# First weights and key pages of a stage fetched during the stage before, and the new keys of a sequence multiplied at once

## The edit

Three things are moved to the stage before the one that uses them: the first two weight groups of a projection (loaded by SyncE and split by GpSimd in the routed stage and in the first output stage), the key pages of the first sequence (fetched in the last group of the projection, into a buffer that also serves as the raw weight buffer), and the first two heads of output weights (in the attention stage). In attention, the probabilities of the 32 new keys go to a separate tile of 4 x 32 columns. They are turned by one transpose per sequence, spread into a block-diagonal tile by VectorE, and multiplied by the new values of all four heads in one product of 512 columns that adds to the sequence's output bank; the output is copied once per sequence. The new values are stored with one row per sequence, head and token. One mask buffer is left. The diff, cut to its core:

```diff
@@ -830,7 +839,11 @@
...
                         .then_inc(x3_out[s], 16)
-            peeled(sp, TILES // 2, body)
+            load_first(sp, 0)
+            body(0, True)
+            load_first(sp, 1)
+            with sp.Fori(1, TILES // 2) as it:
+                body(it, False)
             for s in S2:
@@ -848,7 +861,11 @@
...
                     pool.tensor_tensor(x2b[:, s], x2[:, s], bb2[:], ALU.add).then_inc(x2b_ready, 1)
-            peeled(pool, TILES // 2, body)
+            body(0, True)
+            split_first(pool, 0)
+            with pool.Fori(1, TILES // 2) as it:
+                body(it, False)
+            split_first(pool, 1)
@@ -1173,7 +1190,27 @@
...
-HH = HK // 2
+def first_weights(k, hh):
+    wraw_in = [k.sem(f"first_in{c}_{hh}") for c in range(KC)]
+    high, low = k.sem(f"first_high{hh}"), k.sem(f"first_low{hh}")
+    def load(sp, g):
+        for c in range(KC):
+            if g:
+                sp.wait_ge(low, c + 1)
+            sp.dma_start(k.wraw[:, c, :], k.dram["wqkv"][hh, g, :, c, :]).then_inc(wraw_in[c], 16)
+    def split(pool, g):
+        for c in range(KC):
+            pool.wait_ge(wraw_in[c], 16 * g + 16)
+            pool.tensor_copy(k.wh[:, g, c, :], k.wraw[:, c, :]).then_inc(high, 1)
+            pool.wait_ge(high, g * KC + c + 1)
+            pool.tensor_tensor(k.wl[:, g, c, :], k.wraw[:, c, :], k.wh[:, g, c, :].bitcast(F32), ALU.subtract).then_inc(low, 1)
+    return load, split
@@ -1183,10 +1220,8 @@
...
     tab = sb(f"rtab{hh}", [P, 4, TILES, HD])
-    wraw = sb(f"wraw{hh}", [P, KC, W4])
-    wh = sb(f"wh{hh}", [P, 2, KC, W4], F32R)
-    wl = sb(f"wl{hh}", [P, 2, KC, W4], F32R)
-    sq = sb(f"sq{hh}", [P, HH, HD])
+    wraw, wh, wl = k.wraw, k.wh, k.wl
+    sq = k.kq0[:, (NPP + 1) * HH:, :].rearrange("p (h g) t -> p h (g t)", h=HH)
     ss = sb(f"ss{hh}", [P, 2, HH])
@@ -1202,26 +1237,31 @@
...
     v_out = [n("v_out_a"), n("v_out_b")]
+    k.k_in0, k.kg_in0 = k.lasting_sem(f"k_in_a{hh}"), k.lasting_sem(f"kg_in_a{hh}")
+    kidx_ready = n("kidx_ready")
     GROUPS = 2 + HH
     wsrc = dram["wqkv"]
-    vdst = dram["vnew"].rearrange("h (t p) d -> h t p d", p=P)[hh]
+    vdst = dram["vnew"].rearrange("c (b h n) d -> c b n h d", h=HH, n=NS)[hh]
...
             for c in range(KC):
-                sp.dma_start(wraw[:, c, :], wsrc[hh, 0, :, c, :]).then_inc(wraw_in[c], 16)
+                sp.dma_start(wraw[:, c, :], wsrc[hh, 2, :, c, :]).then_inc(wraw_in[c], 16)
             sp.dma_start(tab[:].rearrange("p j t d -> p (j t d)"), dram["ropetab"]).then_inc(tab_in, 16)
-            for j in range(1, GROUPS):
+            for t in range(TILES):
+                sp.wait_ge(v_kept, t + 1)
+                for b in range(BPT):
+                    sp.dma_start(vdst[t * BPT + b], vs[b * NS:(b + 1) * NS, t % 2, :].rearrange("p (h d) -> p h d", h=HH))\
+                        .then_inc(v_out[t % 2], 16)
+            for j in range(3, GROUPS):
                 for c in range(KC):
-                    sp.wait_ge(wlow, (j - 1) * KC + c + 1)
+                    sp.wait_ge(wlow, (j - 3) * KC + c + 1)
                     sp.dma_start(wraw[:, c, :], wsrc[hh, j, :, c, :]).then_inc(wraw_in[c], 16)
-                if j == 1:
-                    for t in range(TILES):
-                        sp.wait_ge(v_kept, t + 1)
-                        sp.dma_start(vdst[t], vs[:, t % 2, :]).then_inc(v_out[t % 2], 16)
+            sp.wait_ge(wlow, (GROUPS - 2) * KC)
+            load_pages(k, sp, hh, 0, k.kq0, k.k_in0)
             for o in v_out:
-                sp.wait_ge(o, 16 * TILES // 2)
+                sp.wait_ge(o, 16 * BPT * TILES // 2)
@@ -1229,8 +1269,8 @@
...
                 for c in range(KC):
-                    if t == 0:
-                        pe.wait_ge(wlow, g * KC + c + 1)
+                    if t == 0 and (not isinstance(g, int) or g >= 2):
+                        pe.wait_ge(wlow, (g - 2) * KC + c + 1)
                     for x, w in ((k.x3h, wh), (k.x3h, wl), (k.x3l, wh)):
@@ -1274,18 +1314,15 @@
...
-                act.wait_ge(wraw_in[c], g * 16 + 16)
-                if c == 0 and (not isinstance(g, int) or g >= 2):
+                act.wait_ge(wraw_in[c], (g - 2) * 16 + 16)
+                if c == 0:
                     act.wait_ge(proj_done, (g - 1) * TILES)
...
-            for g in range(2):
-                for c in range(KC):
-                    cast(g, c)
             for t in range(TILES):
...
                 if t >= 2:
-                    act.wait_ge(v_out[t % 2], 16 * (t // 2))
+                    act.wait_ge(v_out[t % 2], 16 * BPT * (t // 2))
                 act.copy(vs[:, t % 2, :], pq[:, t % 4, :]).then_inc(v_kept, 1)
@@ -1366,18 +1400,37 @@
...
         def _(pool):
-            def rotated(j):
+            def rotated(j, last):
                 for t in range(TILES):
...
                     for o in range(2):
-                        last = pool.tensor_tensor(cos_part[:, :, o], cos_part[:, :, o], sin_part[:, :, 1 - o], ALU.add)
-                    last.then_inc(sum_ready, 1)
-            with pool.Fori(0, 1 + HH) as j:
-                rotated(j)
+                        half = pool.tensor_tensor(cos_part[:, :, o], cos_part[:, :, o], sin_part[:, :, 1 - o], ALU.add)
+                    half.then_inc(sum_ready, 1)
+                    if last and t == 0:
+                        pool.tensor_copy(k.kidx[:, 0, :], k.kpage[:, 0:PG]).then_inc(kidx_ready, 1)
+                        pool.wait_ge(kidx_ready, 1)
+                        pool.wait_ge(wlow, (GROUPS - 2) * KC)
+                    if last and t < PG:
+                        pool.indirect_dma_start(k.kq0[:, t * HH:(t + 1) * HH, :].rearrange("p h t -> p (h t)"), None,
+                                                dram[f"kpages{hh}"].rearrange("r d c -> (r d) c"),
+                                                bass.IndirectOffsetOnAxis(k.kidx[:, 0, t:t + 1], 0)).then_inc(k.kg_in0, 16)
+            with pool.Fori(0, HH) as j:
+                rotated(j, False)
+            rotated(HH, True)
     k.end_phase(ctx)
...
+def load_pages(k, eng, hh, b, kq, done):
+    _, pages = k.nc.values_load_multi_w_load_instructions(
+        k.table[0:1, bass.ds(b * NPP + PG, NPP - PG)], engines=[mybir.EngineType.SP], min_val=0, max_val=PAGES - 1,
+        skip_runtime_bounds_check_because="the table is clamped to the pages on the chip")
+    for j, page in enumerate(pages, PG):
+        eng.dma_start(kq[:, j * HH:(j + 1) * HH, :],
+                      k.dram[f"kpages{hh}"][bass.ds(page, 1)].rearrange("o p (h t) -> (o p) h t", h=HH)).then_inc(done, 16)
@@ -1390,27 +1443,32 @@
...
     WIDE = 2 * CA
-    kidx = sb("kidx", [P, 2, PG], I32)
+    kidx = k.kidx
     vidx = sb("vidx", [P, 2, VC], I32)
-    kqb = sb("kqb", [P, 2, SLOTS * HH + HH * G, PS])
-    kb = kqb[:, :, 0:SLOTS * HH, :].rearrange("p s (j h) t -> p s j h t", h=HH)
-    qb = kqb[:, :, SLOTS * HH:, :]
-    vb = sb("vb", [P, 2, VC + 1, HH * HD])
-    mask = sb("mask", [P, 2, WIDE])
+    kq = [k.kq0, sb("kq1_", [P, SLOTS * HH + HH * G, PS])]
+    kb = [x[:, 0:SLOTS * HH, :].rearrange("p (j h) t -> p j h t", h=HH) for x in kq]
+    qb = [x[:, SLOTS * HH:, :] for x in kq]
+    vb = sb("vb", [P, 2, VC, HH * HD])
+    vn = sb("vn", [P, 2, HD])
+    fresh = sb("fresh", [P, 2, HH, NS])
+    fT = sb("fT", [P, HH, P])
+    mask = sb("mask", [P, WIDE])
     sm = sb("smin", [P, 2, WIDE])
...
     rv = sb("rv", [P, 2])
-    pT = sb("pT", [P, 2, VC * P + P])
+    pT = sb("pT", [P, 2, VC * P])
     sps = ctx.enter_context(nc.psum_tensor(f"sps{hh}", [P, 2, 2, 512], F32))
...
     ops = ctx.enter_context(nc.psum_tensor(f"ops{hh}", [P, 2, 512], F32))
-    mask_ready, vidx_ready, kq_ready, pad_ready = (
-        n(x) for x in ("mask_ready", "vidx_ready", "kq_ready", "pad_ready"))
+    mask_ready, vidx_ready, kq_ready, fT_done, fT_kept, fresh_done = (
+        n(x) for x in ("mask_ready", "vidx_ready", "kq_ready", "fT_done", "fT_kept", "fresh_done"))
     blank_done = n("blank_done")
-    k_in = [n("k_in_a"), n("k_in_b")]
-    kg_in = [n("kg_in_a"), n("kg_in_b")]
+    k_in = [k.k_in0, n("k_in_b")]
+    kg_in = [k.kg_in0, n("kg_in_b")]
+    wo_raw = k.kq0[:, 0:2 * D // PS, :].rearrange("p (h j) t -> p h (j t)", h=2)
+    wo_in, wo_high, wo_low = n("first_wo_in"), n("first_wo_high"), n("first_wo_low")
     v_in = [n("v_in_a"), n("v_in_b")]
@@ -1438,13 +1488,14 @@
...
                         sp.wait_ge(qk_done, (b - 1) * HH)
-                    load_pages(sp, b, s)
-                    if first:
-                        sp.wait_ge(blank_done, 1)
-                    else:
-                        sp.wait_ge(pv_done, (b - 1) * HH)
-                    sp.dma_start(vb[0:NS, s, VC, :], vnew[bass.ds(b * NS, NS), :]).then_inc(vn_in[s], 16)
+                    if not (first and s == 0):
+                        load_pages(k, sp, hh, b, kq[s], k_in[s])
+                    if not first:
+                        sp.wait_ge(fresh_done, b - 1)
```

(211 more changed lines are left out.)

## The computation

```python
q = einsum('bsd,ed->bse', x, Wq).reshape(bsz, seqlen, 32, 128)   # Wk, Wv likewise, with 8 heads
q, k = _rope(_rmsnorm(q, q_norm_w), pos), _rope(_rmsnorm(k, k_norm_w), pos)
kc = k_cache[block_table].reshape(bsz, 512, 8, 128)              # 16 pages of 32 keys per sequence
vc = v_cache[block_table].reshape(bsz, 512, 8, 128)
k_all, v_all = concatenate([kc, k], axis=1), concatenate([vc, v], axis=1)
scores = einsum('bqhd,bkhd->bhqk', q, repeat(k_all, 4, axis=2)) * SCALE
probs = softmax(where(valid, scores, -1e30))
o = einsum('bhqk,bkhd->bqhd', probs, repeat(v_all, 4, axis=2)).reshape(bsz, seqlen, 4096)
return einsum('bse,de->bsd', o, Wo)
```

## Baseline

| what | value |
|---|---|
| time, median of 3 runs | 1646.32 us (1645.96 to 1647.97) |
| the profiled execution | 1651.85 us, span 1650.1 us |
| TensorE busy | 1483.8 us, 90% of the span |
| VectorE, ScalarE, GpSimd busy | 992.0, 672.6, 742.5 us |
| mean granted clock of TensorE | 0.959 of full |
| DMA | 200.88 MB, mean 122 GB/s |

### One profiled run, no edit

The page is one execution under the profiler, slowest core; times in us unless marked ns, Lnnn a source line. Parts: engine busy times, 40 slices in busy tenths (PEclk is TensorE's granted clock), DMA queues, the critical chain, the costliest instruction groups (busy, mean ns, idle before and its releaser), DMA issues. The chain is left out here.

```text
span 1650.1 us, 31796 instructions
## 1 busy us (share of the span) xinstructions
PE 1483.8 (90%) x8887; PEld 1275.0 (77%) x8887; DVE 992.0 (60%) x2475; ACT 672.6 (41%) x1822; POOL 742.5 (45%) x836
## 2 busy tenths in 40 slices
PE   0679979799959999999899899969999999899898
PEld 0668757588849998998788688758998998788787
DVE  8634466287637776777634288647777777545453
ACT  1010123276635555555411366535555555322311
POOL 7822121066656666666300066556666667200300
PEclk9879979999979999999999999979999999999899
DMA  3540020420047776767411410057777777511201
GB/s 108 182 164 1 0 89 26 166 76 28 0 133 207 206 206 203 206 205 204 130 44 39 177 53 26 0 151 206 208 207 202 208 208 204 162 44 35 90 26 38
DMA packets 177447, 200.88 MB, mean 122 GB/s; under 512 B 25747, under 2 KB 133427, under 8 KB 176116
## 3 DMA queue, kind: packets, MB, share of 16 engines
q1 hardware_dynamic: 150372, 118.30, 23.3%
q0 software_dynamic: 27024, 81.95, 17.2%
HBM read 189.59 MB, written 10.57 MB: 121 GB/s over the span
## 5 line engine op out<-in xcount | busy, mean ns | idle before, releaser
L1512 PE MATMUL ops<-pT,vb 128*128 128x128 f32 x2560 | 327.4, 275 | 0.0
L1512 PEld LDWEIGHTS ops<-pT,vb 128*128 128x128 f32 x2560 | 305.8, 192 | 3.1
L1544 ACT COPY pT<-tps 128x640 f32<-128x640 f32 x256 | 177.2, 692 | 307.0 <-PE tps L1500 306.0
L1470 POOL DMA_INDIRECT vb<-in_vrows,vidx x256 | 244.6, 955 | 127.2 <-issue 77.2
L1593 DVE CUSTOM_DVE_ANT_0 smin<-sps,mask 128x576 f32<-128x576 f32 x256 | 194.0, 758 | 161.2 <-PE sps L1489 151.2
L1375 POOL TENSOR_TENSOR qc<-qc,qs 128x256 f32<-128x256 f32 x160 | 158.8, 1013 | 283.8 <-DVE qs L1355 283.7
L1465 POOL DMA_INDIRECT kqb<-in_kpages,kidx x192 | 185.1, 964 | 98.7 <-POOL kidx L1458 51.4
L1555 ACT ACTIVATE pm<-smin,low 128x544 f32<-128x544 f32 x256 | 192.3, 751 | 31.6 <-DVE low L1593 31.0
L1487 PE MATMUL sps<-kqb 128*128 128x288 f32 x512 | 171.9, 418 | 32.3 <-DMA kqb<-in_kpages 25.9
L1235 PE MATMUL pq<-wh,x3h 128*128 128x512 f32 x384 | 158.6, 413 | 14.0 <-DVE wl L1327 14.0
L1499 PE MATMUL tps<-cst,pm 128*128 128x128 f32 x1024 | 153.9, 273 | 1.3 <-DVE pm L1607 1.3
(11 more groups left out here) (325 smaller groups left out, 2576.6 us busy)
## 6 DMA issues: line engine op xcount, KB each, us to landing
kqb<-in_kpages SPq DMA_DIRECT2D x832, 64.0 KB
wraw<-in_wqkv SPq DMA_DIRECT2D x48, 256.0 KB, 3.4
toep<-scratch_kpad SPq DMA_DIRECT2D x16, 512.0 KB, 4.5
worw<-in_wo SPq DMA_DIRECT2D x32, 256.0 KB, 2.6
rtab<-scratch_ropetab SPq DMA_DIRECT2D x2, 2048.0 KB, 11.0
scratch_vnew<-qc SPq DMA_DIRECT2D x16, 256.0 KB, 2.0
vb<-in_vrows,vidx POOLq DMA_INDIRECT x256
vb<-scratch_vnew SPq DMA_DIRECT2D x64, 64.0 KB
```

The lines of the kernel that those rows point to most:

```text
L1470: pool.indirect_dma_start(vb[:, s, c, :], None, vrows, bass.IndirectOffsetOnAxis(vidx[:, s, c:c + 1], 0)).then_inc(v_in[s], 16)
L1512: last = pe.matmul(ops[:, us, 0:P], vb[:, s, c, h * HD:(h + 1) * HD], pT[:, us, c * P:(c + 1) * P], start=(c == 0), stop=(c == VC))
L1544: act.copy(pT[:, us, :], tps[:].rearrange("p j n -> p (j n)")[:, 0:(VC + 1) * P]).then_inc(pT_kept, 1)
```

## On the chip

New time over old: 0.9844, so faster.

The changed kernel takes 1620.8 us in the median (1613.8 to 1621.8), the kernel before 1646.1 us: 25.4 us less, a ratio of 0.9844, 95% interval 0.9821 to 0.9866. The forecast was 1607 us, 39 less, with a range from 1590 to 1624 us. The profiled execution took 1613.8 us and is the lowest of the four; its span is 38.1 us under that of the one before, of which 4.0 us lie ahead of the first matmul, in code that the change does not touch.

What follows compares the result with a forecast made beforehand. The prediction took TensorE to set the time, with waits at stage starts. Savings of 10 (split weights), 21 (pages), 1 (output weights, net of drain) and 7 us (steady attention) made 39, thus 1607 us, range 1590 to 1624 us.

Steps and rivals of the forecast that it cites:

- 21 us of the waits for pages go: At the two long attention starts, first pages fetched a stage early remove 21 of TensorE's 25.9 us of key-page waits.
- 10 us of the waits for weights go: At stage starts, weights loaded a stage early remove 10 of TensorE's 14.0 us of split-weight waits; the barriers stay.
- 32 us for the stage starts: Saving at stage starts: 10 us split weights, 21 us key pages, 1 us net for output weights after the longer drain.
- 7 of the 20 us that the per-sequence product saves: Steady attention: 0.3 us less in each of 64 sequences makes 20 us, of which 7 count because the page loop isn't shortened.
- the loop in which pages are fetched: Steady attention: SyncE issues pages for 6.54 us and comes round every 10.33 us, leaving 1.6 us after the last issue.
- took VectorE's new work for hidden: Steady attention: VectorE's fresh-key work replaces four copies and was claimed to be hidden; no separate time was given.
- One product of 512 columns costs 0.9 us, so 0.3 us less a sequence: Steady attention: dropping 3 transposes and 8 matmuls saves 1.2 us; the 512-column product adds 0.9 us, so 0.3 us less.
- The way in which it could have ended slower: Steady attention: closer coupling of page issue, scores and product costs 48 us against 32 saved, giving 1662 us; slower: chance 0.03.

## Review

### Why the prediction was right in direction, and 14 us too hopeful

**The main cause of the gain.** The loads moved ahead of the stage starts. With them alone, and attention as before, the kernel took 1627.1 us against 1646.5: 19.4 of the 25.4 us. In the changed kernel, TensorE's way from the last projection matmul to the first scores fell from 21.6 and 21.1 us to 10.3 and 10.3 us; the wait for split weights of 14.0 us became 4.3 us at the barrier.

**21 us of the waits for pages go.** Right as read at the gap (22.1 us in the traces), but it was not all kept. The pages of the second sequence are still begun in the stage itself, 1.2 us after the first scores, and take 6.9 us to issue; TensorE waits for them, 1.7 us in the changed kernel and up to 4.3 us with the moved loads alone, where the attention stages were 0.9 and 1.6 us longer than before. And the first scores now run 2.5 and 1.6 us longer at half the granted clock, as the start was moved forward and TensorE stands idle before it all the same. The forecast took the start of the first sequence for the start of the stage, and had no term for the clock.

**10 us of the waits for weights go.** The waits fell by 9.7 us, but the time by less: between the first matmul of all and the first projection matmul 3.1 us (in other executions with the loads moved from 4.7 less to 0.1 more), between the first output stage and the second projection 4.5 us, and the first projection itself was 2.6 us longer. In the changed kernel a projection matmul of 512 columns starts every 233 ns instead of 227 (48 of the first group in 11.20 and 10.88 us). Part of that is the place of the weights, 32 bytes off a multiple of 64: with two pads that move them, 48 took 10.99 and 10.88 us in the first group of the two halves, but in the later groups of the second half 12.88 us, against 12.93 without pads and 12.72 before. The second projection wasn't longer, as it no longer begins at half the granted clock, under which 4.3 us of its matmuls had lain before. The forecast had neither term.

**The starts summed.** The forecast had 32 us for the stage starts, and 19.4 us were measured with the moved loads alone (12 to 26 us by its interval). This is the larger part of the 14 us that are missing. In the traces the same stretches give more, 23 us between the two spans, so a few of the missing us lie in the spread of single executions.

**7 of the 20 us that the per-sequence product saves are seen.** The size agrees, but isn't firmly measured: the changed kernel is 6.3 us under the one with the moved loads alone, about -1 to 14 us by the intervals, and in the traces most of the difference lies in the first two sequences of a stage and only about 3 us in steady attention. That the number came near is in part luck, as the reason was half right. It named the loop in which pages are fetched (with a round of 10.33 us, read at one turn, where the mean of the kernel before was 10.57 and 10.59 us), and **took VectorE's new work for hidden; that step failed.** With the 13 page transfers of a sequence replaced by one from fixed pages the time did not move (1620.7 us) and the steady period stayed at 10.4 us, with 58 waits for VectorE instead of 35; with one mask of 128x512 per sequence taken from VectorE the time fell by 8.8 us (2 to 16) and the waits for pages rose from 6.2 to 17.9 us; with both changes it fell by 25.8 us, to 1595.0 us. The changed kernel has two limits at 10.35 to 10.43 us a sequence, and TensorE's own work, 9.97 us, is seen only when both are gone. VectorE's mean load was no warning (75% busy in steady attention). The timeline points at the order at the seam between two sequences: the product of 0.86 us keeps TensorE from the next scores, VectorE stands idle for 1.6 us, and then the output copy (0.6 us) and the next mask (0.9 us to the next scores' reduction) follow each other while TensorE needs the probabilities of the last unit. Four copies of 0.29 us had been spread over four units before.

**One product of 512 columns costs 0.9 us, so 0.3 us less a sequence.** Right: 0.86 us. And the saving is 0.36 us, read where the limits don't bind: a sequence takes 10.33 us in the kernel before with its page transfers made one, and 9.97 us in the changed kernel with one transfer and no mask.

**The way in which it could have ended slower** (a closer coupling that costs 0.75 us more in each sequence) did not come: the mean period fell by 0.17 and 0.12 us, of which 0.12 and 0.07 us came with the moved loads alone. The kernel before was already a little above TensorE's own work: with its 13 page transfers made one, the median period went from 10.42 to 10.33 us. The time fell by 8.7 us, but in the trace 7.9 us of that lie in the gaps before the first scores.

**Not settled:** why GpSimd stands still for 1.8 to 2.1 us at two places of each attention stage, which in every trace makes a sequence in the middle longer; what holds the rate of the later projection groups; and how the 19.4 us of the starts split between the weights and the pages in time.

### What to carry to other kernels

When work leaves the engine that is busy all the time, ask for each loop around it (transfers into a buffer, the chain through the other engines) how long its own round is; the new period is the longest of them. If two are equal, relaxing one shows little (0.1 and 8.8 us here, 25.8 us with both): take away both together before you say that neither matters. A step that is gathered from once per unit to once per sequence costs less in sum, but it comes as a burst; laying the bursts of different engines (the long product, the large copy, the next mask) into different units is worth a try, which no run here made. A moved load leaves the next load behind it to be waited for, 1.7 to 4.3 us a stage here. And read mean and median periods side by side: a few long sequences can take back what all the others gain.

### What the runs showed of the hardware

- The place of the moving operand seems to count a little: with the granted clock at 1.00, fp32r matmuls of 512 columns in the first projection group start every 227 ns in the kernel before and every 233 ns with weights 32 bytes off a multiple of 64; with pads that put them back they start every 229 and 227 ns, though the later groups of the second half stayed within 1 ns of the changed kernel's. The Trainium skill (TensorE: Matmul & The Clock Gate, section Wait — 56ns, not 53.3ns?) gives 215.7 ns from start to start for 512 columns when warm; both rates here are above it.
- The issue of 13 page transfers with addresses from a table takes SyncE 6.5 us, and 3.0 us pass between the end of the last scores and the first issue; one transfer of the same bytes and rows from fixed pages is issued in 0.38 us, at once after the scores, and the data were there in time for a period of 9.97 us.
- A short stop of TensorE can cost twice: with the mask left out, four waits for pages of 1.9 to 2.0 us were each followed within 1.2 us by a stretch at half the granted clock, in which the 8 value products of a unit took up to 1.91 us instead of 1.06. Waits of 1.3 and 1.6 us in the same trace, and one of 2.05 us in the kernel before, left the clock full.
